# Edge convolutions of a graph network: harmonics on gathered rows, full partition maps, node attributes kept in SBUF, index tiles by DMA

**Trace summary.** The page is one execution under the profiler, slowest core; times in us unless marked ns, Lnnn a source line. Parts: engine busy times, 40 slices in busy tenths (PEclk is TensorE's granted clock), DMA queues, the critical chain, the costliest instruction groups (busy, mean ns, idle before and its releaser), DMA issues. The chain is left out here.

```text
span 8180.7 us, 134442 instructions
## 1 busy us (share of the span) xinstructions
PE 7488.0 (92%) x36856; PEld 4048.2 (49%) x36856; DVE 6088.4 (74%) x12165; ACT 2821.6 (34%) x6378; POOL 4144.8 (51%) x3581
## 2 busy tenths in 40 slices
PE   8899999978888788987888878999999999999998
PEld 7844444434555478884555577333333333333332
DVE  6677777757777689994444466788888888888886
ACT  6622222213333367772222266222222222222221
POOL 0034344337777633346777700455555565565564
PEclk9999999999898888888999989999999999999999
DMA  8922222212232244442222267778778778778786
GB/s 306 337 44 38 38 37 39 38 33 46 48 48 48 40 152 161 159 154 58 47 47 47 42 232 261 273 280 283 270 274 284 271 274 282 272 276 280 272 277 211
DMA packets 639738, 1345.56 MB, mean 164 GB/s; under 512 B 123100, under 2 KB 239772, under 8 KB 639272
## 3 DMA queue, kind: packets, MB, share of 16 engines
q1 hardware_dynamic: 437736, 1068.26, 37.1%
q0 software_dynamic: 180320, 177.17, 12.6%
q10 hardware_dynamic: 21600, 99.17, 3.3%
HBM read 1038.53 MB, written 305.67 MB: 164 GB/s over the span
## 5 line engine op out<-in xcount | busy, mean ns | idle before, releaser
L1443 POOL TENSOR_TENSOR e_rs<-e_rs,e_a 128x1024 f32<-128x1024 f32 x392 | 925.6, 2361 | 1114.4 <-DVE e_rv L1659 1096.5
L568 POOL DMA_INDIRECT table_X<-e_so,e_si x392 | 642.7, 1640 | 820.6 <-ACT e_so L545 550.3
L1646 DVE TENSOR_TENSOR e_ft<-e_tb,e_a 128x1536 f32<-128x1536 f32 x392 | 688.1, 1755 | 497.2 <-PE e_tb L1726 494.1
L1743 PE MATMUL e_acc<-e_rs,e_w 128*64 128x512 f32 x3136 | 926.7, 603 | 4.2 <-POOL e_rs L1443 4.2
L831 PE MATMUL e_acc<-e_f,e_w 96*96 96x512 f32 (+3 forms) x2548 | 796.9, 606 | 0.0
L1062 DVE TENSOR_TENSOR e_pq<-e_ww,e_gb 96x512 f32<-96x512 f32 x588 | 376.4, 679 | 550.7 <-PE e_gb L1141 549.0
L1743 PE MATMUL e_acc<-e_rv,e_w 128*64 128x512 f32 x2352 | 780.9, 597 | 0.0
L1752 PE MATMUL e_acc<-e_ft,e_w 128*32 128x512 f32 x4704 | 751.5, 598 | 0.0
L1659 DVE TENSOR_TENSOR e_rv<-e_rv,e_a 128x1536 f32<-128x1536 f32 x392 | 686.2, 1751 | 0.7 <-DMA e_rv<-e_spill_v 0.7
L1646 DVE TENSOR_TENSOR e_ft<-e_tb,e_xv 128x1536 f32<-128x1536 f32 x392 | 685.0, 1747 | 0.0
L1133 PE MATMUL e_eb<-e_xt,e_w 80*96 80x512 f32 (+1 forms) x1176 | 589.1, 625 | 12.7 <-DVE e_sv L1067 12.6
(11 more groups left out here) (192 smaller groups left out, 15527.5 us busy)
## 6 DMA issues: line engine op xcount, KB each, us to landing
e_rs<-e_spill_s SPq DMA_DIRECT2D x784, 512.0 KB, 5.9
e_rv<-e_spill_v SPq DMA_DIRECT2D x1568, 192.0 KB, 6.0
table_H<-n_h ACTq DMA_DIRECT2D x98, 640.0 KB
e_xv<-e_spill_v SPq DMA_DIRECT2D x196, 192.0 KB
table_AGG<-n_zero ACTq DMA_DIRECT2D x49, 648.0 KB
n_a<-table_AGG SPq DMA_DIRECT2D x98, 324.0 KB, 4.1
n_x<-in_X SPq DMA_DIRECT2D x49, 640.0 KB, 7.7
table_X<-n_y SPq DMA_DIRECT2D x49, 640.0 KB, 5.1
```

Of the source, the lines that this page charges most:

```text
L568: pool.indirect_dma_start(self.core.d[self.table], bass.IndirectOffsetOnAxis(ap=self.index[at.b][:, t:t + 1], axis=0), self.out[at.b][:, t ...
L1443: pool.tensor_tensor(o, o, A0[at.b][:, :].unsqueeze(1).broadcast_to([P, 2, GR]), ALU.mult).then_inc(ss_made.sem, 1)
L1646: dve.tensor_tensor(FT[c % 2][:, 3 * h:3 * h + 3, :], TB[2 * (c % 2) + h][:, :].unsqueeze(1).broadcast_to([P, 3, GR]), x[at.b][:, :, :], A ...
L1743: ins = pe.matmul(AS[S * half:S * (half + 1), :], lhs, rhs, start=j < 2, stop=True, skip_group_check=True)
```

**Timings so far.**

| | before |
|---|---|
| time, median of 3 (us) | 8191.09 (8187.72 to 8192.27) |
| profiled execution (us) | 8182.39, its span 8180.7 |
| granted TensorE clock, mean | 0.946 |
| busy: PE, DVE, POOL, ACT | 92%, 74%, 51%, 34% |
| DMA packets, bytes | 639738, 1345.56 MB |
| first and last adds of e1 (us of the span) | 1875.3, 2858.6 |

**Computes.**

```python
# L1 (z = node_vec1, one number per node; y = edge_attr_4: y0 scalar, y1 vector of 3)
h = silu(edge_scalars @ Wfc1 / sqrt(fan_in)); w = h @ Wfc2 / sqrt(64)   # per edge, 192 gates
w0, w1, w2, w3 = w[:, :64], w[:, 64:128], w[:, 128:160], w[:, 160:192]
f0 = x0 @ Wl1_0 * z / 8                                     # 64 scalars
f1 = einsum('num,uv->nvm', x1, Wl1_1) * z / sqrt(32)        # 32 vectors of 3
e0, e1 = f0[edge_src], f1[edge_src]
mid0 = w0 * e0 * y0
mid1 = w3 * einsum('eum,em->eu', e1, y1) / sqrt(3)
mid2 = w1[:, :, None] * e0[:, :, None] * y1[:, None, :]
mid3 = w2[:, :, None] * e1 * y0[:, :, None]
# mean (L1) or scaled sum (L2) over the edges of each target node, then Wl2_s, Wl2_v
```

**Patch.** In `edges_conv` the edge's harmonics, multiplied by z, are put on the gathered rows before the transpose, so that no selection matmul and no map per vector component is needed: rows of 256 columns (y0 times the features, the plain scalars, and the dot product of vectors and harmonics) are turned into two maps of 128 partitions. The first linear map takes 2 matmuls, the gates 2 full ones, the products 2 VectorE operations, the mix 8 matmuls of 192 or 193 columns; the outer product with the vector harmonic is made on VectorE after the mix. In e1 the normalisation's subtraction, scale and relu move from VectorE to ScalarE. The z of the source edges is gathered once by GpSimd during n0, the z of the targets during e0, and both are kept in SBUF for e1 and e2. In all edge passes the gather's index tile comes by a SyncE DMA from DRAM and the scatter's by a VectorE copy. Gathered rows are fetched three groups ahead instead of two in e1 and e2.

```diff
@@ -352,7 +350,13 @@
         fold = core.sem(f"{name}_fold")
         rows = lambda a, at: a[bass.ds(at.g * (TN * P), TN * P), :].rearrange("(p t) c -> p (t c)", t=TN)
         n_const = 4 + 2 * (kb > HALF)
+        z_here = core.sem(f"{name}_z_here")
         with nc.Block() as block:
+            @block.gpsimd
+            def _(pool):
+                if with_agg:
+                    gather_attributes(core, pool, "src", z_here)
+
             @block.sync
             def _(sp):
                 def body(at):
...
         self.here = core.moves(f"{name}_gathered", T, 2 if into is None else 1)
 
-    def index_of(self, pool, at):
+    def index_of(self, sp, at):
 
         if at.has(2):
-            pool.wait_ge(self.here.of(at.back(2)), self.here.at(at.back(2)))
-        apart(self.core, pool, at)
-        pool.tensor_copy(self.index[at.b][:, :], self.core.cols[self.end][:, bass.ds(at.g * T, T)]
-                         ).then_inc(self.indexed.sem, 1)
-        pool.wait_ge(self.indexed.sem, self.indexed.at(at))
-        apart(self.core, pool, at)
+            sp.wait_ge(self.here.of(at.back(2)), self.here.at(at.back(2)))
+        sp.dma_start(self.index[at.b][:, :], self.core.d[f"{self.end}_cols"][:, bass.ds(at.g * T, T)]
+                     ).then_inc(self.indexed.of(at), 16)
 
     def fetch(self, pool, at, t):
+        if t == 0:
+            pool.wait_ge(self.indexed.of(at), self.indexed.at(at))
+            apart(self.core, pool, at)
         pool.indirect_dma_start(self.rows[at.b][:, t, 0:self.width], None, self.core.d[self.table],
                                 bass.IndirectOffsetOnAxis(ap=self.index[at.b][:, t:t + 1], axis=0)
                                 ).then_inc(self.here.of(at), 16)
+
+def gather_attributes(core, pool, end, here):
+
+    for t in range(core.edge_groups * T):
+        pool.indirect_dma_start(core.z[end][:, t:t + 1], None, core.d["Z"],
+                                bass.IndirectOffsetOnAxis(ap=core.cols[end][:, t:t + 1], axis=0)
+                                ).then_inc(here, 16)
+    pool.wait_ge(here, 16 * core.edge_groups * T)
...
+    def index_of(self, dve, at):
+        if at.has(2):
+            dve.wait_ge(self.added.of(at.back(2)), self.added.at(at.back(2)))
+        if self.placing:
+            dve.wait_ge(self.placed.sem, self.placed.at(at))
+        apart(self.core, dve, at)
+        dve.tensor_copy(self.index[at.b][:, :], self.core.target[self.end][:, bass.ds(at.g * T, T)]
+                        ).then_inc(self.indexed.sem, 1)
...
@@ -656,21 +670,27 @@
         with nc.Block() as block:
             @block.gpsimd
             def _(pool):
+                def fetch(at, t):
+
+                    ga.fetch(pool, at, t)
+                    if t == 0 and at.has(2):
+                        pool.wait_ge(z_kept.sem, z_kept.at(at.back(2)))
+                        apart(core, pool, at)
+                    pool.indirect_dma_start(ZG[at.b][:, t:t + 1], None, d["Z"],
+                                            bass.IndirectOffsetOnAxis(ap=ga.index[at.b][:, t:t + 1], axis=0)
+                                            ).then_inc(z_here.of(at), 16)
+
                 for g in (0, 1):
-                    ga.index_of(pool, At.of(g))
                     for t in range(T):
-                        ga.fetch(pool, At.of(g), t)
+                        fetch(At.of(g), t)
 
                 def body(at):
                     more = at.within(-2, n)
                     if more:
                         pool.wait_ge(spread.sem, spread.at(at))
-                        ga.index_of(pool, at.back(-2))
-                    if at.within(1, n):
-                        sc.index_of(pool, at.back(1))
                     for t in range(T):
                         if more:
-                            ga.fetch(pool, at.back(-2), t)
+                            fetch(at.back(-2), t)
                         if at.within(1, n):
                             sc.add(pool, at.back(1), t)
                 walk(pool, n, body, lag=1, ahead=2)
...
+                def rows_free(at):
+                    if norm:
+                        pool.wait_ge(relued.sem, relued.at(at))
+                    else:
+                        pool.wait_ge(scaled.sem, scaled.at(at))
+                        pool.wait_ge(vr_made.sem, vr_made.at(at))
+
+                for g in range(3):
+                    if g == 2:
+                        rows_free(At.of(0))
                     for t in range(T):
                         ga.fetch(pool, At.of(g), t)
+
+                def body(at):
+                    more = at.within(-3, n)
+                    if more:
+                        rows_free(at.next())
                     for t in range(T):
+                        if more:
+                            ga.fetch(pool, at.back(-3), t)
                         if at.within(1, n):
                             sc.add(pool, at.back(1), t)
+                walk(pool, n, body, lag=1, ahead=3)
...
+                def relu(at):
+
+                    act.wait_ge(inv.sem, inv.at(at))
+                    if at.has(2):
+                        act.wait_ge(scaled.sem, scaled.at(at.back(2)))
+                        act.wait_ge(vr_made.sem, vr_made.at(at.back(2)))
+                    for t in range(T):
+                        act.activation(HN[at.b][:, t, :], ga.rows[at.b][:, t, :], ACT.Relu, bias=nm[at.b][:, t:t + 1],
+                                       scale=rs[at.b][:, t:t + 1]).then_inc(relued.sem, 1)
+
+                def scale(at):
+
+                    wait_rows(act, at)
+                    act.wait_ge(weighed.sem, weighed.at(at))
+                    if at.has(2):
+                        act.wait_ge(turned.sem, turned.at(at.back(2)))
+                    act.activation(B[at.b][:, :, D:D + S], row[at.b][:, :, 0:S], ACT.Copy).then_inc(scaled.sem, 1)
+                    for t in range(T):
+                        y0 = EY[at.b][:, t, 0:1]
+                        act.activation(B[at.b][:, t, 0:S], row[at.b][:, t, 0:S], ACT.Copy, scale=y0
+                                       ).then_inc(scaled.sem, 1)
+                        act.activation(B[at.b][:, t, S:D].rearrange("p (i u) -> p i u", i=3),
+                                       row[at.b][:, t, S:D].rearrange("p (u i) -> p i u", i=3), ACT.Copy, scale=y0
+                                       ).then_inc(scaled.sem, 1)
...
+                def dot(at):
+
+                    wait_rows(dve, at)
+                    dve.wait_ge(weighed.sem, weighed.at(at))
+                    if at.has(1):
+                        dve.wait_ge(dotted.sem, dotted.at(at.back(1)))
+                    dve.tensor_tensor(VR[:, :, :].rearrange("p t (u i) -> p t u i", i=3),
+                                      row[at.b][:, :, S:D].rearrange("p t (u i) -> p t u i", i=3),
+                                      EY[at.b][:, :, 1:4].unsqueeze(2).broadcast_to([P, T, V, 3]), ALU.mult
+                                      ).then_inc(vr_made.sem, 1)
+                    dve.wait_ge(vr_made.sem, vr_made.at(at))
+                    if at.has(2):
+                        dve.wait_ge(turned.sem, turned.at(at.back(2)))
+                    dve.tensor_reduce(B[at.b][:, :, D + S:2 * P], VR[:, :, :].rearrange("p t (u i) -> p t u i", i=3),
+                                      AX.X, ALU.add).then_inc(dotted.sem, 1)
+
+                def products(at):
                     dve.wait_ge(gate_out.sem, gate_out.at(at))
                     if at.has(2):
                         dve.wait_ge(mixed.sem, mixed.at(at.back(2)))
+                    for h in range(2):
+                        dve.wait_ge(filled.sem, filled.at(at, h + 1))
+                        dve.tensor_tensor(GG[at.b][:, h, :], LB[h][:, :], WW[at.b][:, h, :], ALU.mult
+                                          ).then_inc(made.sem, 1)
+
+                def outer(at):
+
+                    for h in range(2):
+                        dve.wait_ge(part_out.sem, part_out.at(at, h + 1))
+                        if at.has(1):
+                            dve.wait_ge(sc.u_ready.sem, sc.u_ready.at(at.back(1), h + 1))
+                        a = FB[h][:, 0:2 * NF].rearrange("p (t c) -> p t c", t=2)[:, :, n_out:NF]
+                        dve.tensor_tensor(TMP[:, 2 * h:2 * h + 2, :].rearrange("p t (u i) -> p t u i", i=3),
+                                          a.unsqueeze(3).broadcast_to([P, 2, V, 3]),
+                                          EY[at.b][:, 2 * h:2 * h + 2, 1:4].unsqueeze(2).broadcast_to([P, 2, V, 3]),
+                                          ALU.mult).then_inc(outer_made.sem, 1)
+                    for h in range(2):
+                        dve.wait_ge(outer_made.sem, outer_made.at(at, h + 1))
+                        u = sc.U[at.b][:, 2 * h:2 * h + 2, S:D]
+                        dve.tensor_tensor(u, u, TMP[:, 2 * h:2 * h + 2, :], ALU.add).then_inc(sc.u_ready.sem, 1)
...
-                def fill(at, m):
-
```

(247 more changed lines are left out.)

270 lines of the change are left out of this document (83 added, 187 removed).

**Outcome.** The kernel now needs 1.7% more time.

| | before | after |
|---|---|---|
| time, median (us) | 8191.68 (8187.72 to 8203.88, 4 runs) | 8333.23 (8319.3 to 8346.49, 4 runs) |
| ratio to before | | 1.017, 95% interval 1.0149 to 1.0191 |
| profiled execution (us), span | 8182.39, 8180.7 | 8338.51, 8336.5 |
| granted TensorE clock, mean | 0.946 | 0.909 |

What follows compares the result with a forecast made beforehand. It took GpSimd's queue, then its chain of waiting adds, to bound e1 and e2, and TensorE e0 and e3. The sum was 8191 - 300 + 60 + 5 = 7956 us, range 7880 to 8060.

Steps and rivals of the forecast that it cites:

- Pace of the two edge convolutions e1 and e2: In e1 and e2: GpSimd's queue sets the pace; a group falls from 20.06 to 17.0 us, 300 us less.
- Attribute gathers in n0: In n0: gathering the attributes of 25,088 edges there adds an estimated 60 us, at most 143 us.
- e0 with four more gathers a group: In e0: four more gathers fit into POOL's idle time; together with e3, 0 to 10 us more.
- e3, "held by TensorE": In e3: TensorE holds the stage; together with e0, 0 to 10 us more.
- The stated way to a slower kernel: In e1 and e2: TensorE granted 1.2 GHz, groups of 21 us; with n0's 143 us, about 8426 us; slower 0.03.

**Why the prediction was wrong.**

The main cause of the outcome: e3, the last edge pass, became 408 us longer, since the index tile of its gathers is now brought by a DMA that stands too late in SyncE's queue. With GpSimd copying e3's gather indices again, and nothing else undone, the changed kernel took 7925.9 us, against 8333.2; with these DMAs alone put into the old kernel, that took 8577.6 us against 8195.7.

The prediction priced the parts one by one:

- Pace of the two edge convolutions e1 and e2. It said that GpSimd's queue sets it, that removing four attribute gathers and three copies takes 8 us from the queue, that the chain of adds, each waiting for the last to land, comes back as the limit at 17.0 us a group instead of 20.06, and that 300 us are saved. Right in mechanism: the adds now start 4.25 us apart with 1.2 to 1.6 us of waiting for the landing, and a group of e1 takes 17.3 us; in e2 the adds start 4.3 to 4.5 us apart. The stretch of e1 became 145.5 us shorter and the one of n1, e2 and n3 129.1 us, 275 us together.
- Attribute gathers in n0, estimated at 60 us, at most 143 us: the start of e0 came 21 us later here, 11 us later in the profiled execution of the kernel with e3's index copies put back, whose n0 is the same. The price was too high. From 200 to 300 us TensorE's granted clock was 0.91 before, 0.88 here and 0.94 in that other kernel, and GpSimd was through with the gathers before 300 us in both; so part of the 21 us is a difference between executions, and how much the gathers cost wasn't taken apart.
- e0 with four more gathers a group: +1.4 us, as said. TensorE holds this stage (busy 1366 of 1420 us) and GpSimd has idle time in it (busy 704).
- e3, "held by TensorE", and therefore priced at next to nothing with e0, 0 to 10 us together. This is the step that failed. TensorE did hold e3 (busy 2984 of 3009 us before), but that says nothing of how late its feeders may come, and the new place of the index DMAs was given no price of its own. There was little room where it counts: GpSimd makes one product, gathers, makes the next product, and TensorE is not far behind. In one group a wait of 15.15 us left TensorE 6.47 us without work, which puts the slack at 8.7 us (an estimate from that one group). Moving the gather indices took 98 small copies out of GpSimd's program for e3, but made its first gather of each group wait for a DMA of another queue, 14.4 us on the mean.

How the wait comes about: SyncE issues its DMAs in the order of its program. The index that GpSimd needs in a group stands behind four replications (24 DMAs that spread rows over the partitions), each of which waits until TensorE is through with a chunk of the group before. In the steady part of e3 these replications waited for TensorE 205 times, 1287 us in all. In the group looked at GpSimd wanted the index 15.15 us before it could go on: 9.0 us until SyncE issued it, 7.7 of them taken by replication DMAs issued back to back, and 6.2 us from issue to GpSimd's gather. GpSimd cannot go round the gather to its next product, so TensorE is idle for 5.6 us a group on the mean (6.47 here), and its next eight recorded matmuls take 3.68 us in place of 1.94. Over e3, 256 of the 408 us are TensorE's idle time and 152 its slower matmuls. The Trainium skill, page "DMA: Bandwidth & Descriptors", section "Anatomy of one DMA - SWDGE (gpsimd) path", states that DMA engines do not wait on semaphores and that every such wait happens on the issuing sequencer before dispatch. The trace agrees: the waits for TensorE stand in SyncE's queue, and once issued the index transfers landed in 4.8 us, median. With the two DMAs moved ahead of the replications, about 33 us earlier, the kernel took 7932 us although their median landing took 6.1 us.

The rest of the forecast bears the test: its sum, with no loss in e3, was 7956 us, and the two kernels without the wait took 7926 and 7932 us. That this is so close is in part luck, since two errors work against each other: in the kernel that took 7926 us the start of e0 came 11 us later instead of 60, and the stretches with e1 and e2 gave 266.5 us instead of 300. The stated way to a slower kernel (TensorE granted 1.2 GHz in e1 and e2, groups of 21 us) did not happen: the granted clock fell from 0.89 to 0.82 in e1 and from 0.91 to 0.78 in e2, and the adds still set the pace.

**What to carry to other kernels.**

A small copy turned into a DMA of another queue may cost nothing as work, but it takes over every wait, and the issue time of every DMA, that stands ahead of it there: look up what the queue is held by at the place where it is put, and when its reader wants it. Put such a load where its buffer is already free, ahead of the long waits; here that was ahead of four replications, about 33 us or half a group earlier, with the same two index buffers. An engine on whose program the bottleneck hangs every few microseconds may be half idle and still have no time for one wait of 15 us.

**What the runs showed of the hardware.**

In the group of e3 looked at, where TensorE was idle for 6.47 us because GpSimd's product came late, its matmuls were slower for some microseconds after the gap. The view of windows of the changed kernel gives the granted clock (ahead of the last two figures) before the gap, and in the stretch with its end and what follows:

```profile
6562.00:6580.00 18.00, 15.56 (x77) 4.58 (x74) 16.91 (x13) 7.17 (x24) 2.35 (x1) 1.00 0.70 221
6580.00:6590.00 10.00, 5.97 (x17) 1.68 (x20) 5.59 (x3) 0.00 (x0) 9.16 (x5) 0.66 0.67 212
```

The engine was idle from about 6577.6 to 6584.0 us, and the mean clock of the next stretch is 0.66, a mixture of 1.2 and 2.4 GHz. With such a gap in each group the granted clock was 0.96 over the whole of e3, and 1.00 in the kernel with e3's index copies put back; TensorE was busy 3137 us against 2984 for the same matmuls: 152 of the 408 us are slower matmuls, not idle time. The Trainium skill, page "TensorE: Matmul & The Clock Gate", section "What's actually happening", states that a clock gate grants either of these two rates by how busy the engine has been; the eight matmuls of 3.68 us after the gap and of 1.94 us ahead of it agree.

The late product of GpSimd also meets VectorE at work, and VectorE's multiplications of two SBUF tiles then last 2.26 and 2.15 us longer, most of the time of GpSimd's (2.36 and 2.60 us). The first line is an undisturbed one, the other two run while GpSimd multiplies from 6510.87 and from 6581.37:

```profile
6566.91 1.22 DVE L1728 TENSOR_TENSOR e_rs<-e_rs,e_a 128x1024 f32<-128x1024 f32 x1
6510.84 3.48 DVE L1728 TENSOR_TENSOR e_rs<-e_rs,e_a 128x1024 f32<-128x1024 f32 x1
6581.69 3.90 DVE L1733 TENSOR_TENSOR e_rv<-e_rv,e_a 128x1536 f32<-128x1536 f32 x1
```

L1728 and L1733 are two of VectorE's products in e3; L1733 takes 1.75 us else. With e3's index copies put back the longest of L1728's 392 multiplications took 1.23 us, after the change 4.08 us. Here it cost no time that shows: after the 3.90 us VectorE had nothing to do for 7.05 us until TensorE gave it work.
